# Two long cross attentions: five of thirteen value products leave the end of a step and go behind the next step's first score bank

## Chip, core and metric

The program runs on one core of a Trainium2 chip as one launch. Its time is device time in microseconds (us). The engines of a core are TensorE (PE in the profile, with its weight loads listed apart as PEld), VectorE (DVE), ScalarE (ACT), GpSimd (POOL) and the DMA queues, here issued by SyncE (SP). They run side by side, each in its own program order, and meet at semaphores.

## What is computed

The program is a four-layer network on a latent array of 8 sequences x 64 rows x 256 features, with a context of 8 x 1601 x 256. Each layer is a cross attention, a self attention (or another mixer) and a feed-forward part. The change touches the cross attentions of layers 2 and 3, in which 64 latent rows attend to all 1601 context rows of their sequence, with 16 heads of 16 features:

```python
def _L3_xattn_ref(query, key, value, Wq, bq, Wk, bk, Wv, bv, Wo, bo):
    Q = _split_heads(query @ Wq.T + bq)
    K = _split_heads(key @ Wk.T + bk)
    V = _split_heads(value @ Wv.T + bv)
    scores = jnp.einsum('bhqd,bhkd->bhqk', Q, K) / jnp.sqrt(jnp.float32(HEAD_DIM))
    attn = jax.nn.softmax(scores, axis=-1)
    out = jnp.einsum('bhqk,bhkd->bhqd', attn, V)
    ...
    return out @ Wo.T + bo
x = x + _L2_xattn_ref(_layernorm(x, axis=-1), ctx_1024, ctx_1024, L2_xattn_Wq, L2_xattn_Wo)
...
x = x + _L3_xattn_ref(_layernorm(x, axis=-1), ctx_1024, ctx_1024, L3_xattn_Wq, ...)
```

Layer 2 uses one weight for queries, keys and values and no bias, so its keys are its values.

## The kernel before

Everything is one hand-ordered program: each engine has its own function, and waits on semaphores tie them. The class `Cross` serves both layers (`cross2`, `cross3`). It works in 64 steps, 8 sequences (`b`) times 8 pairs of heads (`j`); `J` numbers the steps. A pair of heads makes 128 rows (2 heads x 64 queries), and the 1601 keys are 13 tiles (`KT`) of 128, the last with 65.

What one step means for each engine, in the order of its queue:

- **TensorE** (`pe`, loop from line 936). It makes the scores of step J in four PSUM banks 0 to 3, two matmuls for each bank (lines 859 and 860); called S0 to S3 here. Between them it handles the step before: the exponentials of step J-1 are transposed in four turns of 4, 4, 4 and 1 tiles, T0 to T3 (line 874). All four turns use PSUM bank 4, so each has to wait until the turn before it was copied out. Then come the products of the turned tiles with the values (line 892), two matmuls per tile and 32 columns of the array each, adding up in bank 6. Between these stand the work for later steps: a block of keys (line 822, bank 7) and of values (line 836 in layer 2, line 843 in layer 3, bank 5). In order: S0, T0, S1, S2, S3, T1, in step j = 1 the row sums of the sequence before (`pe_rows`, line 907), keys, T2, values, products of tiles 0 to 7, T3, products of tiles 8 to 12.
- **ScalarE** copies T0 and T1 out of bank 4 (line 1125), makes three exponentials from the score banks (line 1130), copies the keys (line 1080 or 1082) and the values (line 1104 or 1111), and once per sequence copies bank 6 for the row sums (`act_rows`, line 1135).
- **VectorE** takes the maximum of the four score banks (lines 1186 and 1188), in step 1 the row sums (lines 1198 and 1200), in steps 1 to 4 splits a block of the next sequence's context (`dve_x`, line 1168), and copies T2 and T3 out of bank 4 (line 1194).
- **GpSimd** splits the keys into two parts (lines 1007 and 1011) and casts a block of the next context (`pool_x`, line 991), which VectorE's split needs.

The waits that matter here: the products of tiles 8 to 11 wait for VectorE's copy of T2, those of tile 12 for its copy of T3, and T3 itself for the copy of T2:

```python
elif kt in (8, 12):
    pe.wait_ge(self.pT_dve, 2 * J + kt // 4 - 1)
...
elif c == 3:
    pe.wait_ge(self.pT_dve, 2 * J + 1)
```

A score bank may be overwritten when the exponentials have read it (`exp_done`), and a turn needs those exponentials. The copies of the turned tiles lie in two buffers, for even and for odd steps.

Of the kernel before, what the change touches and what calls it, by code (L numbers as in the profile page):

```python
# [23 lines left out]
B, S, D = 8, 64, 256  # L24
# [6 lines left out]
KT = FULL + 1  # L31
# [34 lines left out]
def program(nc, A, out):  # L66
    with ExitStack() as ctx:
# [57 lines left out]
        def row(name, i=0, w=None):  # L125
            a, full = row_at[name]
            return rows[0:1, a + i:a + i + (w or full)]
# [23 lines left out]
        def bank(i, w=CHUNK, p=P):  # L151
            return ps[0:p, i, 0:w]
# [61 lines left out]
        def ln_pe(pe, s, n, src):  # L214
            pe.wait_ge(stage_done, s)
            for t in range(T):
                pe.wait_ge(ln_norm, 4 * n + t + 1)
                for k in range(K2):
                    ins = pe.transpose(ps[:, 2 * (t // 2) + k, (t % 2) * P:(t % 2 + 1) * P],
                                       src[:, t, k * P:(k + 1) * P], ident)  # L220
                if t % 2:
                    ins.then_inc(ln_turned, 1)
# [33 lines left out]
        def ffn_act(act, h0, func, bias, hidden):  # L256
            for j in range(8):
                act.wait_ge(hid_psum, h0 + j + 1)
                act.activation(hidden[:, j, :], bank(j % 4), func, bias=bias(j)).then_inc(hid_ready, 1)
# [279 lines left out]
        class Local:  # L539
# [24 lines left out]
            def pe_scores(self, pe, g):  # L564
                for jj in range(4 if self.masked else 0):
                    pe.matmul(bank(self.at(4 * g + jj)), ident, self.maskt, start=True, stop=False)
                for b in range(B):
                    for jj in range(4):
                        rows_ = slice(32 * jj, 32 * jj + 32)
                        ins = pe.matmul(ps[:, self.at(4 * g + jj), b * S:(b + 1) * S],  # L570
                                        self.q[rows_, g, b * 2 * S:(b + 1) * 2 * S],
                                        self.k[rows_, g, b * S:(b + 1) * S], start=not self.masked,
                                        stop=(not self.masked or b == B - 1))
                ins.then_inc(self.s_psum, 1)

            def pe_turn(self, pe, p):
                pe.wait_ge(self.normed, 8 * self.order + p + 1)
                for i in range(4):
                    ins = pe.transpose(ps[:, self.at(p), i * P:(i + 1) * P], self.sm[:, p, i * P:(i + 1) * P], ident)
                ins.then_inc(self.pT_psum, 1)  # L580
# [162 lines left out]
        class Cross:  # L743
# [54 lines left out]

            def J(self, b, j):

                return UNITS_OF_FIRST + self.nj * self.U(b) + j
# [46 lines left out]
            def pe_scores(self, pe, b, j, which):  # L848
                J, m, pair = self.J(b, j), j // 4, j % 4
                for c in which:  # L850
                    if J:
                        pe.wait_ge(self.exp_done, 3 * J - 2 + min(c, 2))
                    if pair == 0:
# [8 lines left out]

            def pe_turn(self, pe, J, turns):
                for c in turns:
                    pe.wait_ge(self.exp_done, 3 * J + min(c, 2) + 1)
                    if c in (1, 2):
# [44 lines left out]
            def pe(self, pe, s):  # L911
                W = wp[self.slot]
                pe.wait_ge(stage_done, s)
                pe.wait_ge(wp_loaded[self.slot], 64 * self.loads)
                for quad in range(4):
                    for half in range(2):
                        for k in range(K2):
                            ins = pe.matmul(ps[64 * half:64 * half + 64, quad, :],
                                            W[:, 0, k, quad * 64:(quad + 1) * 64], hT[:, k, :],
                                            start=(k == 0), stop=(k == K2 - 1))  # L920
                    ins.then_inc(self.q_psum, 1)
                pe.wait_ge(self.w_ready, self.order + 1)
                for c in range(4):
                    self.pe_k(pe, 0, 0, c, 4 + c)
                for i in range(3 if self.shared else 4):
                    pe.wait_ge(self.k_kept, 8 * self.U(0) + i + 1)
                    self.pe_v(pe, 0, i, 4 + i)
                pe.wait_ge(self.v_kept, self.nv(0) + 2)
                if not self.shared:
                    self.pe_v(pe, 0, 4, 5)  # L930
                    pe.wait_ge(self.v_kept, self.nv(0) + 4)
                pe.wait_ge(self.q_ready, 4 * self.order + 4)
                for b in range(B):
                    u = self.U(b)
                    for j in range(self.nj):
                        k, v = self.slots(b, j)
                        J = self.J(b, j)
                        later = b or j
                        done = (b if j else b - 1, (j - 1) % self.nj)
                        self.pe_scores(pe, b, j, (0,))  # L940
                        if later:
                            self.pe_turn(pe, J - 1, (0,))
                        self.pe_scores(pe, b, j, (1, 2, 3))
                        if later:
                            self.pe_turn(pe, J - 1, (1,))
                        if j == 1 and b:
                            self.pe_rows(pe, b - 1)
                        if k[0] < B:
                            pe.wait_ge(self.k_kept, 8 * self.U(k[0]) + 4 * k[1] + k[2])
                            self.pe_k(pe, *k, 7)  # L950
                        if later:
                            self.pe_turn(pe, J - 1, (2,))
                        for vb, i in v:
                            if vb < B:
                                pe.wait_ge(self.v_kept, self.nv(vb) + i)
                                self.pe_v(pe, vb, i, 5)
                        if later:
                            self.pe_pv(pe, *done, range(0, 8))
                            self.pe_turn(pe, J - 1, (3,))
                            self.pe_pv(pe, *done, range(8, KT))  # L960
                last = self.J(B, 0)
                self.pe_turn(pe, last - 1, range(4))
                self.pe_pv(pe, B - 1, self.nj - 1, range(KT))
                self.pe_rows(pe, B - 1)
                pe.wait_ge(self.oT_final, self.order + 1)
                for t in range(T):
                    if self.biased:
                        pe.matmul(bank(t, D), one_row, row("bo3"), start=True, stop=False)
                    for k in range(K2):
                        ins = pe.matmul(bank(t, D), self.oT[:, k, t * P:(t + 1) * P], W[:, 3, k, :],  # L970
                                        start=(k == 0 and not self.biased), stop=(k == K2 - 1))
                    ins.then_inc(self.y_ps, 1)
# [164 lines left out]
            def act(self, act, s):  # L1137
                act.wait_ge(stage_done, s)
                for c in range(4):
                    self.act_k(act, 0, 0, c, 4 + c)  # L1140
                    self.act_high(act, c)
                for i in range(3 if self.shared else 5):
                    self.act_v(act, 0, i, (4, 5, 6, 7, 5)[i])
                for b in range(B):
                    for j in range(self.nj):
                        k, v = self.slots(b, j)
                        J = self.J(b, j)
                        if b or j:
                            self.act_turn(act, J - 1)
                        self.act_exp(act, J, 0)  # L1150
                        self.act_exp(act, J, 1)
                        if k[0] < B:
                            self.act_k(act, *k, 7)
                        self.act_exp(act, J, 2)
                        for vb, i in v:
                            if vb < B:
                                self.act_v(act, vb, i, 5)
                        if j == 0 and b:
                            self.act_rows(act, b - 1)
                self.act_turn(act, self.J(B, 0) - 1)  # L1160
                self.act_rows(act, B - 1)

# [1613 lines left out]
```

## Time and profile before

| what | value |
|---|---|
| median of 3 runs | 2755.53 us (2754.73 to 2757.3) |
| profiled execution, its own time | 2754.59 us |
| its span, first to last instruction | 2752.8 us |
| TensorE busy over the span | 2480.7 us, 90% |
| TensorE's share of the chain that ended last | 74% |
| VectorE, ScalarE, GpSimd busy | 54%, 40%, 23% |
| steps of the two cross attentions | 1391 to 1815 us and 2097 to 2577 us |
| products with the values, line 892 | 6656 matmuls, 179.0 us busy |

The two loops take 424 and 480 us of the span. In the timeline of a step every row has a start, a length, and in brackets the idle time of its engine before it with what ended it. Matmuls overlap in the array, so a matmul's listed length is longer than its distance to the next one; this text goes by distances between starts.

### The profile page before, as it was taken

What the parts mean: (1) busy time and instruction counts of PE and PEld (TensorE: products, weight loads), DVE (VectorE), ACT (ScalarE), POOL (GpSimd) and SP (SyncE); (2) the same over time, 40 slices, a digit from 0 to 9 for tenths busy, and PEclk for the clock granted to TensorE, in tenths of its full rate; (3) what the DMA queues carried; (4) which work ended last, traced back from release to release, by engine and by line L of the source; (5) the groups of instructions that cost most, each with busy time, mean ns of one, the idle gap of its engine ahead of it and who ended that gap; (6) DMA issues with size and microseconds to landing.
All of it is one profiled execution on the core that took longest, in us unless ns stands there. A gap on an engine that the chain in (4) does not pass through costs nothing.

```text
span 2752.8 us, 47877 instructions
## 1 busy us (share of the span) xinstructions
PE 2480.7 (90%) x19374; PEld 1866.2 (68%) x19374; DVE 1490.6 (54%) x3039; ACT 1104.0 (40%) x1831; POOL 626.8 (23%) x754
## 2 busy tenths in 40 slices
PE   6999999978898888779989999979998999999678
PEld 3778888645455467458767777757996778777445
DVE  5665564263552646457766555546666555455342
ACT  3333333232322322333255656534443555555421
POOL 1121111000000000110156565500004555555000
PEclk9999999989899889889999999988999999999779
DMA  3000000011001011022110010011211100000232
GB/s 124 25 25 25 25 25 31 19 65 53 22 31 53 0 46 58 24 85 92 48 49 26 29 46 26 2 62 62 92 47 49 49 26 26 26 26 2 84 108 100
DMA packets 74641, 124.72 MB, mean 45 GB/s; under 512 B 5653, under 2 KB 56119, under 8 KB 74424
## 3 DMA queue, kind: packets, MB, share of 16 engines
q1 hardware_dynamic: 74424, 121.66, 13.1%
q8 instruction: 157, 2.57, 0.4%
q14 instruction: 60, 0.48, 0.1%
HBM read 121.12 MB, written 0.52 MB: 44 GB/s over the span
## 4 chain that ended last, share of the span: by engine, by line
PE 74%; DVE 14%; ACT 4%; issue 2%; DVEq 2%; POOL 2%; POOLq 1%; DMA 1%; SPq 0%; ACTq 0%
PE ps L365 8%; PE ps L1417 7%; PE ps L874 7%; PE ps L380 6%; PE ps L1394 5%; PE ps L892 4%; PE ps L859 4%; PE ps L822 3%; PE ps L860 3%; PE ps L843 3%; PE ps L243 2%; PE ps L251 2%; PE ps L1788 2%; PE ps L1405 1%; DVE w_all L1194 1%
## 5 line engine op out<-in xcount | busy, mean ns | idle before, releaser
L1186 DVE TENSOR_REDUCE scratch<-ps 128x1 f32<-128x512 f32 (+1 forms) x512 | 270.5, 570 | 168.9 <-PE ps L860 168.7
L874 PE MATMUL ps<-consts,w_all 128*128 128x128 f32 (+1 forms) x1664 | 278.8, 281 | 38.4 <-DVE w_all L1194 23.4
L1125 ACT ACTIVATE w_all<-ps 128x512 f32<-128x512 f32 x256 | 153.5, 600 | 339.1 <-PE ps L874 339.1
L1130 ACT ACTIVATE w_all<-ps,scratch 128x512 f32<-128x512 f32 (+1 forms) x384 | 257.5, 708 | 6.5 <-DVE scratch L1188 6.5
L874 PEld LDWEIGHTS ps<-consts,w_all 128*128 128x128 f32 (+1 forms) x1664 | 195.5, 140 | 87.1 <-issue 33.3
L365 PE MATMUL ps<-rounded 128*128 128x512 f32 x984 | 240.2, 403 | 7.7 <-issue 5.3
L1194 DVE COPY w_all<-ps 128x512 f32<-128x512 f32 (+1 forms) x256 | 125.2, 489 | 215.7 <-PE ps L874 215.4
L1011 POOL TENSOR_TENSOR rounded<-w_all,rounded 64x512 fp32r<-64x512 f32 x240 | 231.9, 966 | 25.3 <-issue 1.3
L365 PEld LDWEIGHTS ps<-rounded 128*128 128x128 f32 x984 | 189.0, 195 | 51.1 <-DVE rounded L519 5.8
L1417 PE MATMUL ps<-scratch 128*128 128x256 f32 (+2 forms) x896 | 205.4, 383 | 0.0
L859 PE MATMUL ps<-rounded,hT_rounded 128*128 128x512 f32 (+1 forms) x512 | 202.0, 394 | 2.9 <-ACT scratch L1104 2.8
L1007 POOL CAST rounded<-w_all 64x512 fp32r<-64x512 f32 x240 | 127.0, 529 | 328.1 <-ACT w_all L1080 185.7
L1394 PE MATMUL ps<-rounded,wp_rounded 128*128 128x512 f32 (+1 forms) x768 | 187.7, 381 | 2.5 <-ACT scratch L1515 1.4
L1417 PEld LDWEIGHTS ps<-scratch 128*128 128x128 f32 (+2 forms) x896 | 165.0, 190 | 30.4 <-issue 10.6
L822 PE MATMUL ps<-rounded 128*128 128x512 f32 (+1 forms) x768 | 184.3, 377 | 0.0
L380 PE MATMUL ps<-rounded 128*128 128x256 f32 x1368 | 173.0, 286 | 11.2 <-DVE rounded L519 8.1
L380 PEld LDWEIGHTS ps<-rounded 128*128 128x128 f32 x1368 | 169.3, 194 | 17.9 <-DVE rounded L519 9.7
L892 PE MATMUL ps<-w_all,scratch 128*32 128x64 f32 (+1 forms) x6656 | 179.0, 224 | 2.3
L687 POOL MEMSET scratch<- 128x2048 f32 x3 | 5.4, 1805 | 735.6 <-ACTq L212 735.6
L860 PE MATMUL ps<-rounded 128*128 128x512 f32 (+1 forms) x512 | 171.4, 367 | 0.0
L892 PEld LDWEIGHTS ps<-w_all,scratch 128*32 128x32 f32 (+1 forms) x6656 | 117.3, 109 | 58.3 <-DVE w_all L1194 22.6
L1394 PEld LDWEIGHTS ps<-rounded,wp_rounded 128*128 128x128 f32 x768 | 126.8, 192 | 31.4 <-issue 9.9
(369 smaller groups left out, 4158.0 us busy)
## 6 DMA issues: line engine op xcount, KB each, us to landing
scratch<-in_ctxT SPq DMA_DIRECT2D x32, 801.0 KB, 5.7
w<-in_w_l SPq DMA_DIRECT2D x16, 1024.0 KB, 7.6
scratch<-in_ctx SPq DMA_DIRECT2D x24, 512.0 KB, 5.6
w<-in_w_l SPq DMA_DIRECT2D x16, 512.0 KB, 4.2
w<-in_w_l SPq DMA_DIRECT2D x27, 256.0 KB, 3.2
scratch<-in_w_l SPq DMA_DIRECT2D x6, 1024.0 KB, 13.2
w<-in_fc_w SPq DMA_DIRECT2D x8, 512.0 KB, 4.7
w<-in_mproj_w SPq DMA_DIRECT2D x4, 1024.0 KB, 7.7
```

What stands on the lines that cost most here:

```text
L365: ins = pe.matmul(bank(bk), w[ii][:, k, m * P:(m + 1) * P], self.hT[jj][:, k, :], start=(n == 0 and k == 0), stop=(n == 2 and k == K2 - 1))
L380: ins = pe.matmul(bank(4 + t, D), self.hid[ii][:, m, t * P:(t + 1) * P], w2[jj][:, m, :], start=(m == 0 and n == 0), stop=(m == nh - 1 and ...
L822: ins = pe.matmul(bank(into, w), self.w[i][:, k, m * P:(m + 1) * P], self.xT[x_][:, k, a:a + w], start=(n == 0 and k == 0), stop=(n == 2 a ...
L859: pe.matmul(bank(c, w), self.q_all[:, quad, at:at + 2 * S], keys, start=True, stop=False)
L860: pe.matmul(bank(c, w), self.q_low[:, quad, at:at + 2 * S], keys, start=False, stop=True)\
L874: ins = pe.transpose(ps[0:n, 4, i * P:(i + 1) * P], self.p[J % 2][:, kt * P:kt * P + n], ident)
L892: ins = pe.matmul(ps[at:at + 32, 6, j * S:(j + 1) * S], v[0:n, self.v_at(kt, h):self.v_at(kt, h) + 32], pT[0:n, kt, hh * S:(hh + 1) * S], ...
L1011: pool.tensor_tensor(self.stacks[other, 2 * m + half, a:a + w], self.kept[n % 2][rows_, 0:w], own(self.stacks)[rows_, 2 * m + half, a:a + ...
L1130: act.activation(self.p[J % 2][:, a:z], ps[:, 0:4, :].rearrange("p a b -> p (a b)")[:, a:z], ACT.Exp, bias=self.st[:, J % 2:J % 2 + 1]).th ...
L1186: dve.tensor_reduce(part[:, c:c + 1], bank(c, self.WIDTHS[c]), AX.X, ALU.max)
L1394: ins = pe.matmul(bank(c, w), self.q[b % 2][i][:, k, 2 * j * S:(2 * j + 2) * S], self.xT[b % 2][x_][:, k, a:a + w], start=(n == 0 and k == 0),
L1417: ins = pe.matmul(bank(6, D), self.pT[0:n, kt, :], self.m[b % 3][0:n, kt, :], start=(kt == 0), stop=(kt == KT))
```

## The change

On TensorE, the products of tiles 8 to 12 leave the end of their step. They now stand in the step after it, behind its S0 and ahead of T0. The row sums of a sequence need its last products, so the copy of bank 6 (`act_rows`) is written at the head of step 1, where it was at the end of step 0. At the end of a loop the last two steps' rests are done accordingly.

```diff
                         self.pe_scores(pe, b, j, (0,))
+                        if b or j >= 2:
+
+                            self.pe_pv(pe, b if j >= 2 else b - 1, (j - 2) % self.nj, range(8, KT))
                         if later:
                             self.pe_turn(pe, J - 1, (0,))
                         self.pe_scores(pe, b, j, (1, 2, 3))
@@
                         if later:
                             self.pe_pv(pe, *done, range(0, 8))
                             self.pe_turn(pe, J - 1, (3,))
-                            self.pe_pv(pe, *done, range(8, KT))
                 last = self.J(B, 0)
-                self.pe_turn(pe, last - 1, range(4))
+                self.pe_turn(pe, last - 1, (0,))
+                self.pe_pv(pe, B - 1, self.nj - 2, range(8, KT))
+                self.pe_turn(pe, last - 1, (1, 2, 3))
                 self.pe_pv(pe, B - 1, self.nj - 1, range(KT))
@@
+                        if j == 1 and b:
+                            self.act_rows(act, b - 1)
                         if b or j:
                             self.act_turn(act, J - 1)
@@
-                        if j == 0 and b:
-                            self.act_rows(act, b - 1)
```

On TensorE, from T3 at the end of one step to T0 in the next (layer 2, sequence 0 going over to 1). `128x512` is a score matmul, `65x128` is T3, `32x64` a product, `unit_pT_by_dve` VectorE's copies of the turns, `unit_exp_done` the exponentials. Before:

```order
L874 MATMUL ps<-consts,w_all 65x128 [waits unit_pT_by_dve,unit_exp_done]
L892 MATMUL ps<-w_all,scratch 32x64 [waits unit_pT_by_dve,cross_v_kept]
L892 MATMUL ps<-w_all,scratch 32x64 x7
L892 MATMUL ps<-w_all,scratch 32x64 [waits unit_pT_by_dve]
L892 MATMUL ps<-w_all,scratch 32x64
L859 MATMUL ps<-rounded,hT_rounded 128x512 [waits cross_q_blocks,cross_k_low,unit_exp_done]
L860 MATMUL ps<-rounded 128x512
L874 MATMUL ps<-consts,w_all 128x128 [waits unit_pT_by_dve,unit_exp_done]
```

In the changed kernel:

```order
L874 MATMUL ps<-consts,w_all 65x128 [waits unit_pT_by_dve,unit_exp_done]
L859 MATMUL ps<-rounded,hT_rounded 128x512 [waits cross_q_blocks,cross_k_low,unit_exp_done]
L860 MATMUL ps<-rounded 128x512
L892 MATMUL ps<-w_all,scratch 32x64 [waits unit_pT_by_dve,cross_v_kept]
L892 MATMUL ps<-w_all,scratch 32x64 x7
L892 MATMUL ps<-w_all,scratch 32x64 [waits unit_pT_by_dve]
L892 MATMUL ps<-w_all,scratch 32x64
L874 MATMUL ps<-consts,w_all 128x128 [waits unit_pT_by_dve,unit_exp_done]
```

Ten products with their two waits have changed places with two score matmuls; nothing else moved.

On TensorE at the end of a loop, where no step follows, from T3 of the last but one step to T1 of the last. Before:

```order
L874 MATMUL ps<-consts,w_all 65x128 [waits unit_pT_by_dve,unit_exp_done]
L892 MATMUL ps<-w_all,scratch 32x64 [waits unit_pT_by_dve,cross_v_kept]
L892 MATMUL ps<-w_all,scratch 32x64 x7
L892 MATMUL ps<-w_all,scratch 32x64 [waits unit_pT_by_dve]
L892 MATMUL ps<-w_all,scratch 32x64
L874 MATMUL ps<-consts,w_all 128x128 [waits unit_pT_by_dve,unit_exp_done]
L874 MATMUL ps<-consts,w_all 128x128 x3
L874 MATMUL ps<-consts,w_all 128x128 [waits unit_pT_by_act,unit_exp_done]
```

In the changed kernel:

```order
L874 MATMUL ps<-consts,w_all 65x128 [waits unit_pT_by_dve,unit_exp_done]
L874 MATMUL ps<-consts,w_all 128x128 [waits unit_pT_by_dve,unit_exp_done]
L874 MATMUL ps<-consts,w_all 128x128 x3
L892 MATMUL ps<-w_all,scratch 32x64 [waits unit_pT_by_dve,cross_v_kept]
L892 MATMUL ps<-w_all,scratch 32x64 x7
L892 MATMUL ps<-w_all,scratch 32x64 [waits unit_pT_by_dve]
L892 MATMUL ps<-w_all,scratch 32x64
L874 MATMUL ps<-consts,w_all 128x128 [waits unit_pT_by_act,unit_exp_done]
```

Here the ten products have moved from ahead of T0 to behind it. The queues of ScalarE, VectorE, GpSimd and SyncE hold the same instructions in the same order as before: on ScalarE the copy of bank 6 was the last instruction of step 0 and is now the first of step 1.

## Rows read from the trace of the kernel before

**Rows 1.** Both loops: us, busy of PE PEld DVE ACT POOL, clock, DMA share, GB/s.

```profile
1391.00:1815.00 424.00, 401.94 (x5301) 319.49 (x5304) 242.37 (x492) 251.05 (x449) 234.51 (x310) 0.99 0.07 25
2097.00:2577.00 480.00, 454.30 (x5774) 372.31 (x5773) 249.39 (x499) 267.38 (x451) 240.46 (x316) 1.00 0.06 22
```

**Rows 2.** Timeline, one step boundary of layer 2: start us, length us, engine, line.

```profile
1534.95 0.68 ACT L1130 ACTIVATE w_all<-ps,scratch 128x512 f32<-128x512 f32 x1
1534.98 0.60 PE L874 MATMUL ps<-consts,w_all 128*128 128x128 f32 x4
...
1535.42 0.60 PE L836 MATMUL ps<-consts,w_all 128*128 128x128 f32 x4
...
1535.95 0.49 PEld L892 LDWEIGHTS ps<-w_all,scratch 128*32 128x32 f32 x32 [0.17 <-issue]
...
1536.53 0.33 PE L874 MATMUL ps<-consts,w_all 128*65 128x128 f32 x1
...
1536.79 0.27 PEld L892 LDWEIGHTS ps<-w_all,scratch 128*32 128x32 f32 x16
...
1536.89 0.29 DVE L1194 COPY w_all<-ps 65x128 f32<-65x128 f32 x1 [0.58 <-PE ps L874]
1537.23 0.14 PEld L892 LDWEIGHTS ps<-w_all,scratch 65*32 65x32 f32 x4 [0.18 <-DVE w_all L1194]
...
1537.47 0.50 PE L859 MATMUL ps<-rounded,hT_rounded 128*128 128x512 f32 x1
1537.58 0.19 PEld L860 LDWEIGHTS ps<-rounded 128*128 128x128 f32 x1
...
1537.81 0.39 PE L860 MATMUL ps<-rounded 128*128 128x512 f32 x1
...
1538.05 0.60 PE L874 MATMUL ps<-consts,w_all 128*128 128x128 f32 x4
...
1538.40 0.48 PE L859 MATMUL ps<-rounded,hT_rounded 128*128 128x512 f32 x1
...
1538.72 0.39 PE L860 MATMUL ps<-rounded 128*128 128x512 f32 x1
```

**Rows 3.** Line 892 alone: ns min/median/max, then what its engine waited for (us, times).

```profile
L892 PEld LDWEIGHTS ps<-w_all,scratch x6656: 105/109/178, 1401.0 to 2576.7; 128*32 128x32 f32 x180, 65*32 65x32 f32 x16
L892 PE MATMUL ps<-w_all,scratch x6656: 217/218/318, 1401.0 to 2576.8; 128*32 128x64 f32 x180, 65*32 65x64 f32 x16
...
  DVE w_all L1194: 22.6, 126
```

**Rows 4.** Waits of TensorE's matmuls in 1391 to 2580 us: total us, times, longest.

```profile
PE ps L874 <- DVE w_all L1194: 23.4, 55, 2.4
```

**Rows 5.** Timeline, layer 2, from the keys of a step 2 to T3 of step 3.

```profile
1515.85 0.60 ACT L1082 ACTIVATE w_all<-ps 128x512 f32<-128x512 f32 x1
...
1520.67 1.04 POOL L991 CAST rounded<-scratch 128x1024 fp32r<-128x1024 f32 x1 [0.23 <-issue]
...
1521.74 1.23 DVE L1168 TENSOR_TENSOR rounded<-scratch,rounded 128x1024 fp32r<-128x1024 f32 x1 [0.59 <-POOL rounded L991]
...
1523.72 0.29 PE L874 MATMUL ps<-consts,w_all 128*65 128x128 f32 x1 [0.73 <-DVE w_all L1194]
```

**Rows 6.** Timeline, layer 3, in a step 2, up to its T3.

```profile
2181.54 1.04 POOL L991 CAST rounded<-scratch 128x1024 fp32r<-128x1024 f32 x1 [0.23 <-issue]
...
2182.61 1.23 DVE L1168 TENSOR_TENSOR rounded<-scratch,rounded 128x1024 fp32r<-128x1024 f32 x1
...
2184.64 0.29 PE L874 MATMUL ps<-consts,w_all 128*65 128x128 f32 x1 [0.29 <-DVE w_all L1194]
```

**Rows 7.** Timeline of ScalarE, layer 2: the copy of bank 6 between two steps.

```profile
1503.95 0.60 ACT L1135 ACTIVATE x<-ps 128x512 f32<-128x512 f32 x1 [0.56 <-PE ps L892]
```

**Rows 8.** Timeline of TensorE at the end of layer 2's loop: the last T0 and T1.

```profile
1809.95 0.66 PE L874 MATMUL ps<-consts,w_all 128*128 128x128 f32 x4
1811.39 0.63 PE L874 MATMUL ps<-consts,w_all 128*128 128x128 f32 x4 [0.78 <-ACT w_all L1125]
```

## Prediction, made before the changed kernel was run

> **What bounds the kernel now.** I read the windows of the two loops first, then the timeline of one step boundary, then who waits for whom, then the chain into the steps that look different. In the loops TensorE is busy 401.94 of 424 us and 454.30 of 480 us, and its granted clock is 0.99 and 1.00, the upper level; VectorE, ScalarE and GpSimd are busy little over half the time [rows 1]. So a step lasts as long as TensorE's row of work, and only a hole in that row, or a chain that TensorE really waits for, is worth anything. The timeline shows the hole that the change aims at [rows 2]. T3 starts at 1536.53, the products of tiles 8 to 11 begin loading at 1536.79, and their loads end at 1537.06. The four loads of tile 12 begin only at 1537.23, when VectorE's copy of T3 (1536.89, 0.29 long) is there. S0 of the next step comes at 1537.47. This wait is in the records 126 times, 22.6 us in all, always 0.18 [rows 3]: 63 boundaries in each of two loops. TensorE's other wait for the same engine is T3's own, for the copy of T2: 23.4 us, 55 times [rows 4]. That one stays where it is.
>
> **The change part by part.** Both kernels do the same work, so I compare one stretch, from the start of T3 to the start of S1. Before it is 1538.40 - 1536.53 = 1.87 us [rows 2]. After, the order in it is T3, S0, products, T0, S1; its pieces, as distances between starts, come from the same rows.
> - T3 to S0: four transposes ahead of four others take 1535.42 - 1534.98 = 0.44, so one takes 0.11.
> - S0's first matmul to its second: 0.32, as S1 behind T0 shows (1538.40 to 1538.72).
> - S0's second matmul to the products: 0.24 to the next full-width instruction (1537.81 to 1538.05), and a switch to 32-column products on top. No row has that switch behind a score matmul. Behind four transposes it costs 0.53 - 0.44 = 0.09 (1535.42 to 1535.95), behind T3 0.26 - 0.11 = 0.15. I take 0.12, between the two: 0.36.
> - The 20 products with nothing to wait for: 32 of them load in 0.49, one load being 0.109 [rows 3], so one follows another by 0.012; 20 take 0.34. From the end of the loads to T3 it is 1536.53 - 1536.44 = 0.09. Together 0.43.
> - T0 to S1: 0.35 now, with T0's weights loaded ahead during S0. Behind products they are not, and four transposes take up to 0.44. I take 0.41, nearer to the second because T3 behind products shows no load ahead either.
>
> The sum is 0.11 + 0.32 + 0.36 + 0.43 + 0.41 = 1.63, a gain of 0.24 us per boundary. A second way gives the same: the loads of tiles 8 to 12 span 1536.79 to 1537.37, 0.58, where 20 in a row take 0.34. With the low ends (0.09, 0.35) the stretch is 1.54 and the gain 0.33; with the high ends (0.15, 0.44, and 0.34 inside S0 as 1537.47 to 1537.81) it is 1.71 and the gain 0.16.
>
> The moved waits are met by then. Tile 8 starts 0.11 + 0.32 + 0.36 = 0.79 after T3, tile 12 some 0.2 later, and the copy of T3 is done 1537.18 - 1536.53 = 0.65 after it. Behind these waits T0, S1 and all that follows are now queued, where S0 was first; without the cover the 0.24 would be lost again. S0 itself asks for the first exponential of the step before: even the second ended at 1535.63, and S0 would be asked for at 1536.64, 1.0 us later. VectorE gets S0 earlier than before and S1 to S3 in the old rhythm, so its last maximum keeps its distance to S1. No queue of GpSimd, SyncE or VectorE is passed by anything.
>
> The copy of bank 6 (0.60, [rows 7]) stands on ScalarE ahead of T0's copy, as it did. It can start when the last products' results are there, 0.23 + 0.22 [rows 3] = 0.45 after their start; T0's results come 0.43 + 0.60 = 1.03 after it, and the copy ends at about 1.1. I cost it at nothing: T1 stands behind six more score matmuls. Were it exposed in full, it would be 0.60 in each of 14 steps, 8 us.
>
> **Where the gain does not arrive.** In layer 2's step 3 T3 waits 0.73 for the copy of T2. That copy is late because VectorE splits context first (1521.74), and the split waited 0.59 for GpSimd's cast, which hangs on keys copied in step 2 at 1515.85 [rows 5]. This chain crosses one boundary, so the 0.24 saved at that boundary only lengthens the wait. In layer 3 the same holds in step 2: the cast ends at 2182.58 and the split starts at 2182.61, with no slack, and T3 waits behind it [rows 6]. Seven sequences of eight have a next context to cast, so 14 boundaries of 126 gain nothing. At the two loop ends the products move behind T0, into the 0.78 that T1 waits for ScalarE [rows 8]: there the products and the switch into them, 0.43 + 0.12 = 0.55, vanish on top.
>
> Sum: 126 x 0.24 - 14 x 0.24 + 2 x 0.55 = 30.2 - 3.4 + 1.1 = 27.9 us. The profiled execution took 2754.6 us, 0.9 under the median of the runs; 2754.6 - 27.9 = 2726.7, and by the median 2727.6. I say 2727.5. The ends of the gain give 112 x 0.16 + 1.1 = 19.0 and 112 x 0.33 + 1.1 = 38.1, that is 2736.5 and 2717.4.
>
> A rule of the Trainium skill is worth weighing here. First the row: the weight load of S0's second matmul starts at 1537.58, while the first one (1537.47, 0.50 long) is in the array, both over all 128 rows [rows 2]. The Trainium skill, "TensorE: Matmul & The Clock Gate", section "Part 3: Packing small matmuls", says that a weight load overlaps matmuls in flight only when its row group is another one. The trace does not agree; by the rule S0 would follow T3 no faster than the products do now.
>
> **The rivals.**
> - *The copies of T2 are the real bound.* If all 55 boundaries where T3 waits for VectorE [rows 4] gained nothing, 71 x 0.24 + 1.1 = 18.1 remain: 2737.5. For it speaks the chain of rows 5. Against it: in most of those steps the copy follows T2 of its own step, and so comes earlier with it. Chance 0.13.
> - *Weights are not loaded ahead.* S0 comes 0.26 after T3, as the products do now, in place of 0.11. The gain per boundary falls to 0.09: 112 x 0.09 + 1.1 = 11.2, so 2744.3. Against it stands the load at 1537.58. Chance 0.05. (It is the rule just named that would bring this about.)
> - *The wait is traded for an emptying of the array*, that is no change. If a load of products must wait until S0's second matmul has left the array (0.39 long), the products come 0.39 + 0.11 + 0.12 = 0.62 after it and not 0.36. That eats 0.26 of 0.24, and the time stays within 3 us of 2755.5. Against it: products behind transposes start 0.09 after their place. No row has 512 columns ahead of them. Chance 0.07.
> - *Slower: the array empties on both sides.* Besides, T0's load waits for the last product to leave: 0.23 + 0.22 + 0.11 = 0.56 and not 0.43. Then both switches cost 0.39 against 0.24, 126 x 0.15 = 19 us: 2774.5. It turns slower from where the two switches cost 0.28 more than I took. Against it: T3 follows products 0.09 after the end of their loads. Chance 0.06.
> - That the order would not change is excluded: it is read off the program.
>
> **How the numbers follow.** The forecast has 0.69, the rivals 0.13, 0.05, 0.07 and 0.06. A measurement of this kernel tells about 0.2%, 5.5 us, from no change. Faster by more than that: 0.69 + 0.13 + 0.05 = 0.87; within it 0.07; slower 0.06. The range reaches from the low end, 2717, over the first rival to 2743. It leaves out the last three rivals, 0.18, and little else.
>
> **What would show it.** In the changed profile, the wait of line 892's loads for line 1194 should be gone, 126 times. The stretch from T3 to S1 should be near 1.63, with products 0.36 behind S0's second matmul. T3's wait in layer 2's step 3 should grow from 0.73 to about 0.97, and the step after a split in layer 3 should stay as it is. The two loops should last some 14 us less each. I am wrong if the products come more than 0.5 behind S0, if T0 or T1 begins to wait for ScalarE inside the loop, or if the 55 waits of T3 grow by the amount saved.

## The result, and the profile after

The changed kernel takes 2724.15 us (median of 4 runs, 2723.32 to 2724.32), the kernel before 2755.13 (2752.69 to 2757.30). The ratio is 0.989 [0.9878, 0.9902], so it is faster by 31.0 us; 27.9 were forecast. The profiled execution took 2724.0 us. First its page, the span and the busy time of the engines:

```profile
span 2722.2 us, 47877 instructions
...
PE 2449.7 (90%) x19374; PEld 1841.3 (68%) x19374; DVE 1489.9 (55%) x3039; ACT 1103.8 (41%) x1831; POOL 628.7 (23%) x754
```

The span is 30.6 us shorter. Then the windows of the two loops, columns as in [rows 1]:

```profile
1391.00:1800.00 409.00, 386.42 (x5287) 307.12 (x5287) 241.54 (x491) 251.62 (x451) 236.01 (x311) 0.99 0.07 26
2081.00:2549.00 468.00, 439.51 (x5784) 360.28 (x5783) 249.88 (x500) 268.60 (x453) 240.91 (x316) 1.00 0.06 23
```

The clock is the same as in [rows 1], and so is the work of VectorE, ScalarE and GpSimd within 1.5 us. PEld is busy 12 us less in each loop. The windows were laid by eye; I measure a loop from its first T3 to its last, read from the timelines.

| kernel | loop of layer 2 | between the loops | loop of layer 3 | span |
|---|---|---|---|---|
| before | 410.24 | 304.00 | 456.86 | 2752.8 |
| after | 396.35 | 301.07 | 442.28 | 2722.2 |
| difference | -13.9 | -2.9 | -14.6 | -30.6 |

The loops give 28.5 us, and 2.9 lie between them, in code that the change does not touch; they are taken up at the end.

The same step boundary as [rows 2], in the timeline of the changed kernel (layer 2; lines past 940 have moved on by three or four, so VectorE's copy of T2 and T3 is line 1198 now, ScalarE's copies of T0 and T1 line 1129):

```profile
1532.93 0.32 PE L874 MATMUL ps<-consts,w_all 128*65 128x128 f32 x1
1532.99 0.19 PEld L859 LDWEIGHTS ps<-rounded,hT_rounded 128*128 128x128 f32 x1
1533.01 0.48 PE L859 MATMUL ps<-rounded,hT_rounded 128*128 128x512 f32 x1
...
1533.30 0.29 DVE L1198 COPY w_all<-ps 65x128 f32<-65x128 f32 x1 [0.58 <-PE ps L874]
1533.33 0.40 PE L860 MATMUL ps<-rounded 128*128 128x512 f32 x1
1533.66 0.37 PEld L892 LDWEIGHTS ps<-w_all,scratch 128*32 128x32 f32 x20 [0.37 <-ACT scratch L1108]
...
1534.12 0.66 PE L874 MATMUL ps<-consts,w_all 128*128 128x128 f32 x4
...
1534.54 0.48 PE L859 MATMUL ps<-rounded,hT_rounded 128*128 128x512 f32 x1
```

The twenty products now load in one run, 0.37 us, where they loaded in two with a hole between. The records list that hole as 0.18, from the end of one load to the start of the next. By starts it is longer: taken singly, the seventeenth of the twenty loads starts 0.29 after the sixteenth in the kernel before and 0.03 after it in the changed one (medians), a hole of about 0.25. The copy of T3 runs beside S0 and ends at 1533.59, before the first of them starts. From T3 (1532.93) to S1 (1534.54) it is 1.61 us, before 1.87 [rows 2].

Line 892 alone, what its engines waited for (us, times), and below it the one row of TensorE's waits (total us, times, longest) that answers to [rows 4]:

```profile
  issue: 47.6, 180
  ACT scratch L1108: 13.9, 38
```

```profile
PE ps L874 <- DVE w_all L1198: 27.1, 56, 2.4
```

The wait for the copy of T3, 22.6 us in 126 times [rows 3], is no longer listed for line 892. What is listed is idle time of the weight loads behind S0 while TensorE's matmul side is at work: the 0.37 above lies beside S0's two matmuls. It is not time of the step. The total of line 874, which is nearly all T3's wait for the copy of T2, went from 23.4 to 27.1 us.

### The profile page after: what moved, and what is told of

Same layout as the page of the kernel before. It is cut to its first block, busy times and chain, and to the rows that moved or that the text cites. A ratio compares the mean times of both kernels' runs of the same rounds, so it can differ in the third digit from the quotient of the medians.

```text
span 2722.2 us, 47877 instructions
## 1 busy us (share of the span) xinstructions
PE 2449.7 (90%) x19374; PEld 1841.3 (68%) x19374; DVE 1489.9 (55%) x3039; ACT 1103.8 (41%) x1831; POOL 628.7 (23%) x754
## 4 chain that ended last, share of the span: by engine, by line
PE 73%; DVE 14%; ACT 4%; issue 2%; DVEq 2%; POOL 2%; POOLq 1%; DMA 1%; SPq 0%; ACTq 0%
PE ps L365 8%; PE ps L874 7%; PE ps L1421 7%; PE ps L380 6%; PE ps L1398 5%; PE ps L892 3%; PE ps L822 3%; PE ps L860 3%; PE ps L859 3%; PE ps L843 3%; PE ps L243 2%; PE ps L251 2%; PE ps L1792 2%; PE ps L1409 1%; DVE rounded L1172 1%
## 5 line engine op out<-in xcount | busy, mean ns | idle before, releaser
L874 PE MATMUL ps<-consts,w_all 128*128 128x128 f32 (+1 forms) x1664 | 285.9, 285 | 42.0 <-DVE w_all L1198 27.1
L874 PEld LDWEIGHTS ps<-consts,w_all 128*128 128x128 f32 (+1 forms) x1664 | 185.6, 140 | 85.5 <-issue 32.6
L380 PE MATMUL ps<-rounded 128*128 128x256 f32 x1368 | 173.1, 286 | 11.2 <-DVE rounded L519 8.1
L892 PE MATMUL ps<-w_all,scratch 128*32 128x64 f32 (+1 forms) x6656 | 153.2, 224 | 0.0
```

The source lines that it names most:

```text
L380: ins = pe.matmul(bank(4 + t, D), self.hid[ii][:, m, t * P:(t + 1) * P], w2[jj][:, m, :], start=(m == 0 and n == 0), stop=(m == nh - 1 and ...
L874: ins = pe.transpose(ps[0:n, 4, i * P:(i + 1) * P], self.p[J % 2][:, kt * P:kt * P + n], ident)
L892: ins = pe.matmul(ps[at:at + 32, 6, j * S:(j + 1) * S], v[0:n, self.v_at(kt, h):self.v_at(kt, h) + 32], pT[0:n, kt, hh * S:(hh + 1) * S], ...
```

## The experiments

**Is the copy of T3 what TensorE waited for?** One more small VectorE instruction ahead of T3's copy, into space that nobody reads, lengthens the copy. In the kernel before it should cost its length at each boundary, in the changed one nothing.

```diff
                 o, i = self.turned(J, c)
+                if c == 3:
+                    dve.tensor_copy(self.st[0:TAIL, 16:32], i[:, 0, 0:16])
                 dve.tensor_copy(o, i).then_inc(self.pT_dve, 1)
```

In the kernel before:

> The kernel before, with one more small instruction on VectorE: 16 columns of T3 are copied to a spare place ahead of T3's own copy, in all 128 steps. The shortest VectorE row on the page's loop lines is 0.16 us (line 1188), so T3's copy should end some 0.16 us later. Theory (the change saved TensorE's wait for T3's copy): each of 126 boundaries gets 0.16 longer, +20 us, 2775 us. Rival (the gain came from S0's earlier place, which gives VectorE and ScalarE more time): VectorE is idle 43% of the loops, and the kernel stays within 3 us of 2755.

It took 2768.51 us (2764.13 to 2769.43), ratio 1.0045 [1.0029, 1.0062]. In its profiled execution, the lowest of the four, the loops are 9.3 us longer and the span 9.5; the other runs are 3.6 to 5.3 us above it and have no trace. From the timeline, and from TensorE's waits over both loops (total us, times, longest):

```profile
1531.58 0.17 DVE L1195 COPY scratch<-ps 65x16 f32<-65x16 f32 x1 [0.48 <-PE ps L874]
1531.67 0.28 DVE L1196 COPY w_all<-ps 65x128 f32<-65x128 f32 x1
```

```profile
PEld ps L892 <- DVE w_all L1196: 32.9, 126, 0.3
```

The wait rose from 22.6 us [rows 3] to 32.9, by 0.08 in each of 126 boundaries. The instruction is listed with 0.17, but the copy begins 0.09 after it: the two overlap. So the expectation's price, 0.16, was twice what the copy cost. The sign and the place are the theory's: the wait and the loops both grew by what the copy came later.

In the changed kernel:

> The changed kernel with the same extra VectorE instruction ahead of T3's copy. Theory: the copy now ends 0.65 + 0.16 = 0.81 us after T3, and tile 12's loads come 0.92 after it (0.72 for the first product in the changed kernel's timeline, 0.20 for sixteen loads), so it is hidden: 2724 to 2728 us. If the copy of T3 were still on the path, it would be +20 us, 2744.

2725.9 us (2722.2 to 2728.55), ratio to the kernel before 0.9893 [0.9875, 0.9911], and the loops 395.95 and 442.35: unchanged within 0.4 us. The timeline of a boundary:

```profile
1531.97 0.33 PE L874 MATMUL ps<-consts,w_all 128*65 128x128 f32 x1
...
1532.33 0.17 DVE L1199 COPY scratch<-ps 65x16 f32<-65x16 f32 x1 [0.58 <-PE ps L874]
1532.42 0.28 DVE L1200 COPY w_all<-ps 65x128 f32<-65x128 f32 x1
...
1532.69 0.53 PE L892 MATMUL ps<-w_all,scratch 128*32 128x64 f32 x20
```

The copy now ends 0.73 after T3, at 1532.70. Tile 12 is the first to ask for it, and comes 16 x 0.012 = 0.19 after 1532.69. The cover behind S0 is real, with a little to spare.

**Must all five tiles move?** Only tile 12 waited. Here tiles 8 to 11 go back behind T3, and its four products alone stand behind S0.

```diff
-                            self.pe_pv(pe, b if j >= 2 else b - 1, (j - 2) % self.nj, range(8, KT))
+                            self.pe_pv(pe, b if j >= 2 else b - 1, (j - 2) % self.nj, range(12, KT))
...
                             self.pe_turn(pe, J - 1, (3,))
+                            self.pe_pv(pe, *done, range(8, 12))
```

> Only the products of tile 12, the ones that wait for T3's copy, go behind the next step's S0; those of tiles 8 to 11 stay between T3 and S0. The wait is gone as in the change, but the array switches between full width and 32 columns once more per boundary. Theory with the prediction's switch prices (0.09 to 0.15 into the products, 0.09 out of them, weights of S0 not loaded ahead): T3 to S1 is 0.26 + 0.36 + 0.33 + 0.36 + 0.24 + 0.41 = 1.96 to 1.90, against 1.87 before, so 2759 to 2767 us, no gain at all. Rival (only the wait counts, switches are free): 0.18 to 0.28 less per boundary, 2720 to 2733 us.

2761.05 us (median of 10 runs, 2755.58 to 2765.14), ratio 1.0023 [1.0014, 1.0033]: slower than before, as the theory said. TensorE's timeline:

```profile
1542.27 0.33 PE L874 MATMUL ps<-consts,w_all 128*65 128x128 f32 x1
...
1542.53 0.43 PE L892 MATMUL ps<-w_all,scratch 128*32 128x64 f32 x16
...
1542.89 0.50 PE L859 MATMUL ps<-rounded,hT_rounded 128*128 128x512 f32 x1
...
1543.22 0.39 PE L860 MATMUL ps<-rounded 128*128 128x512 f32 x1
...
1543.55 0.30 PE L892 MATMUL ps<-w_all,scratch 65*32 65x64 f32 x4
...
1543.78 0.66 PE L874 MATMUL ps<-consts,w_all 128*128 128x128 f32 x4
...
1544.19 0.48 PE L859 MATMUL ps<-rounded,hT_rounded 128*128 128x512 f32 x1
```

The wait is gone here too. But four products that need 4 x 0.012 = 0.05 of loads take 0.33 + 0.23 from S0's second matmul to T0, where that step took 0.24 [rows 2]; and T0 to S1 takes 0.41 for 0.35. The stretch from T3 to S1 is 1.92 us, 0.05 over the 1.87 of before; times 126 that is 6 us, and the loops grew by 5.4. One more visit to narrow products costs more than the wait did. The change wins because it moves that visit and does not add one.

**Behind S0, or only behind something?** The same products one place later, behind T0.

```diff
                         self.pe_scores(pe, b, j, (0,))
+                        if later:
+                            self.pe_turn(pe, J - 1, (0,))
                         if b or j >= 2:
 
                             self.pe_pv(pe, b if j >= 2 else b - 1, (j - 2) % self.nj, range(8, KT))
-                        if later:
-                            self.pe_turn(pe, J - 1, (0,))
                         self.pe_scores(pe, b, j, (1, 2, 3))
```

> The five tiles' products go one place further, behind S0 and T0, ahead of S1. S0 stands as early as in the changed kernel, the wait for tile 12 is covered even better, and there are as many switches. But T0 uses the same PSUM bank as T3 and needs T3's copy: at the loop's end in the changed kernel T0 comes 0.76 after T3 with a wait of 0.47. Theory (the moved products also cover T0's wait for that bank): T0 would be ready at 0.64 after T3 and is held until about 0.77, and products behind transposes take 0.53 + 0.46, so T3 to S1 is 1.76 against 1.60 in the changed kernel: +20 us, 2744 us. Rival (any place behind S0 is as good): 2724 us.

2752.73 us (10 runs, 2749.82 to 2756.13), ratio 0.9992 [0.9982, 1.0001]: no measurable gain is left in the whole time, where the theory left 10 us; the loops of the profiled execution are 3.0 us shorter than before. The timeline of a step 1:

```profile
1502.00 0.29 PE L874 MATMUL ps<-consts,w_all 128*65 128x128 f32 x1 [0.18 <-DVE w_all L1198]
...
1502.77 0.63 PE L874 MATMUL ps<-consts,w_all 128*128 128x128 f32 x4
...
1503.32 0.53 PE L892 MATMUL ps<-w_all,scratch 128*32 128x64 f32 x20
...
1503.90 0.60 ACT L1139 ACTIVATE x<-ps 128x512 f32<-128x512 f32 x1 [1.45 <-PE ps L892]
...
1504.39 0.59 ACT L1129 ACTIVATE w_all<-ps 128x512 f32<-128x512 f32 x1
...
1505.13 0.63 PE L874 MATMUL ps<-consts,w_all 128*128 128x128 f32 x4
```

Two things are to be seen. T0 uses bank 4, as T3 does, and comes 0.77 after T3, since it has to wait for the same copy: the hole has gone from the products to T0. The stretch from T3 to S1 is 1.79 to 1.82 us there, not 1.60. And in step 1 ScalarE's copy of bank 6 (line 1139) has to wait for these products and holds up T0's copy behind it, so T1 comes 2.36 after T0. That step lasts 7.61 us against 7.22 in the changed kernel. This second price I had not reckoned with. In the changed kernel the products stand ahead of T0 and give the copy of T3 the time that T0 needs.

**Does each loop give its half?** The new order in layer 2 alone:

```diff
-                        if b or j >= 2:
+                        if self.shared and (b or j >= 2):
...
                             self.pe_turn(pe, J - 1, (3,))
+                            if not self.shared:
+                                self.pe_pv(pe, *done, range(8, KT))
```

> The change in the first of the two long cross attentions only (layer 2); layer 3 keeps the old order. Theory (a saving per boundary inside each loop): layer 2's loop gives its 13.7 us as in the changed kernel's trace, layer 3's nothing: 2741 us. If a good part of the gain came from outside the loops, from a higher granted clock in the stage behind layer 2's loop (0.66 and 1.00 in the changed kernel's trace, 0.50 and 0.69 before), the time would be 2 to 3 us lower, 2738.

2742.38 us (2736.45 to 2744.02), ratio 0.9957 [0.9943, 0.9971], beside 2754.27 for the kernel before. The loops last 394.76 and 457.01: layer 2 gained 15.5, layer 3 nothing. Of the 15.5, 1.5 are not the edit's. They lie in one step, the second of the first sequence, from T3 to T3 (columns as in [rows 1]; first the changed kernel, then layer2_only):

```profile
1404.64:1412.32 7.68, 7.68 (x84) 6.06 (x84) 4.38 (x8) 3.36 (x6) 4.03 (x5) 0.78 0.01 2
1404.39:1410.61 6.22, 6.22 (x83) 4.98 (x84) 4.38 (x8) 3.39 (x6) 4.08 (x5) 1.00 0.01 3
```

Both kernels have the same work in the same order there; what the profile shows to differ is the granted clock, 0.78 against 1.00. The kernel before has 0.78 too (7.91 us). So layer 2 gave 14.0, as in the changed kernel, and the gain adds up loop by loop. In behind_t0, tile12_only and double_copy_before this step had 1.00 as well and took 6.42 to 6.54 us; held against the kernel before, their loops look 1.4 to 1.5 us better than their edits make them: behind_t0 gained 1.5 and not 3.0, tile12_only lost 6.8 and not 5.4, and double_copy_before lost 10.7 and not 9.3, of which 1.1 lie at the ends of its two loops, where its clock was at 0.50.

**Where the gain does not arrive: is it GpSimd's queue?** The prediction took 14 boundaries out because T3 there hangs on GpSimd's cast of the next context through VectorE's split. GpSimd makes that cast behind the keys of the step. Here the cast goes first.

```diff
                         k = self.slots(b, j)[0]
+                        if b + 1 < B and j < 4:
+                            self.pool_x(pool, b + 1, j)
                         if k[0] < B:
                             self.pool_k(pool, *k)
-                        if b + 1 < B and j < 4:
-                            self.pool_x(pool, b + 1, j)
```

On the changed kernel:

> The changed kernel, and on GpSimd the cast of the next context stands ahead of the split of the keys in each step, not behind it. The cast then ends some 5 us earlier. Theory (in 14 boundaries the saving only lengthened T3's wait, because that chain runs over GpSimd's cast and VectorE's split): T3's wait falls from 0.99 to about 0.2 in layer 2's step 3 and from 0.52 to 0.29 in layer 3's step 2, 7 x 0.8 + 7 x 0.23 = 7 us, 2717 us. Rival (T3 waits there for VectorE's own queue, whatever GpSimd does): 2724 us.

2710.13 us (2707.16 to 2718.09), ratio 0.9844 [0.9824, 0.9865]; that is 14 us under the changed kernel, more than the 7 expected. The timeline up to T3 in layer 2's step 3, to be held against [rows 5], and TensorE's wait for VectorE's copies:

```profile
1507.92 1.17 POOL L995 CAST rounded<-scratch 128x1024 fp32r<-128x1024 f32 x1 [0.81 <-PE ps L822]
...
1513.10 1.22 DVE L1172 TENSOR_TENSOR rounded<-scratch,rounded 128x1024 fp32r<-128x1024 f32 x1
...
1515.06 0.29 PE L874 MATMUL ps<-consts,w_all 128*65 128x128 f32 x1
```

```profile
PE ps L874 <- DVE w_all L1198: 16.0, 49, 0.9
```

The cast is over 4 us before the split, the split waits for nothing, and T3 has no wait at all, where it had 0.73 before and 0.99 in the changed kernel. So not only the lost saving came back but the wait itself went: step 3 of layer 2 fell from 6.80 to 5.89 us, step 2 of layer 3 from 6.34 to 6.11, and in the first sequence from 7.04 to 6.10. In the loops that makes 8.2 + 3.0 = 11.2 us; the rest lies outside them. Of the 8.2, 1.5 are again the clock in the second step of layer 2's first sequence (7.68 to 6.20, as in layer2_only); whether the early cast, which takes a wait of 2.36 us from the T3 ahead of that step, helped to keep the clock up is not shown, since layer2_only had that wait (2.28) and kept it too. The expectation counted the lost saving and part of the wait.

The same swap on the kernel before shows what it is worth without the change:

> The kernel before with the same swap on GpSimd alone. Theory: T3's wait falls from 0.73 to 0.2 in layer 2's step 3, and hardly in layer 3: 7 x 0.53 = 4 us, about 1 more in layer 3's first sequence, 2750 us. Together with the run above it shows what the change's own saving was in the 14 boundaries: 3 to 4 us that were lost in the changed kernel should come back (a difference of 34 us between the two kernels with the swap, against 31 without). Rival: no change, 2755 us.

2745.25 us (2743.1 to 2749.12), ratio 0.9967 [0.9955, 0.998]; 9.0 under the 2754.27 of the kernel before, where 4 to 5 were expected, and 6.2 in the loops. With the cast first, the change itself is worth 2745.25 - 2710.13 = 35.1 us, without it 31.0; in the loops 33.5 against 28.5. That is what the 14 boundaries had kept back: 3.4 us by the prediction, some 4 to 5 by these pairs.

**The other half of that chain.** VectorE makes the split ahead of the copies of T2 and T3. Here it goes behind them, on the changed kernel:

```diff
-                        if 1 <= j <= 4 and b + 1 < B:
-                            self.dve_x(dve, b + 1, j - 1)
                         if b or j:
                             for c in (2, 3):
                                 self.dve_turn(dve, J - 1, c)
+                        if 1 <= j <= 4 and b + 1 < B:
+                            self.dve_x(dve, b + 1, j - 1)
```

> The changed kernel, and VectorE's split of the next context stands behind its copies of T2 and T3, not ahead of them. T2's copy then hangs neither on GpSimd's cast nor on the split. Theory: T3's wait goes from 0.21 and 0.99 to at most 0.1 in layer 2's steps 1 and 3, and from 0.65 and 0.52 to 0.29 in layer 3's steps 1 and 2; VectorE's maximum of S0 comes later but has 1.0 us of slack on ScalarE's side: 7 x (0.1 + 0.9) + 7 x (0.36 + 0.23) = 11 us, 2713 us. Rival (the late split delays the maxima, and with them the exponentials and S0 of the next step): what is saved at T3 is lost at the exponentials, 2724 us or more.

2716.38 us (2713.65 to 2718.35), ratio 0.9862 [0.9846, 0.9878]: between the theory's 2713 and the rival's 2724. Step 3 of layer 2 fell to 5.77 us, but step 4 rose from 6.17 to 6.71. The timeline from step 3 into step 4:

```profile
1518.15 1.04 POOL L995 CAST rounded<-scratch 128x1024 fp32r<-128x1024 f32 x1 [0.23 <-issue]
...
1519.45 1.21 DVE L1172 TENSOR_TENSOR rounded<-scratch,rounded 128x1024 fp32r<-128x1024 f32 x1
...
1520.58 2.07 DVE L1190 TENSOR_REDUCE scratch<-ps 128x1 f32<-128x512 f32 x4
```

The split is still short of the late cast and now stands ahead of the four maxima of step 4, which begin as it ends. The wait moved from T2's copy to the maxima. So both halves together:

> The changed kernel with both of the last edits: GpSimd casts the next context ahead of the keys' split, and VectorE splits it behind its copies of T2 and T3. In the run with the split moved alone, step 4 of layer 2 took 6.71 us against 6.16, because the split in step 3 waited for the cast and held back the maximum of step 4's S0; with the early cast this should go. Expected by the steps of the two traces: against the early cast alone 0.27 + 0.12 less per sequence in layer 2's steps 1 and 3 and 0.36 less in layer 3's step 1, seven sequences each: 5.3 us less, 2705 us. If the two edits hinder each other, 2710 to 2716 us.

2709.22 us (2703.05 to 2710.35), ratio 0.9832 [0.9818, 0.9845], the lowest median here, though its interval overlaps that of cast_first, and not the 2705 expected. Its loops last 385.80 and 437.10 us, 4.5 less than with the early cast alone; step 4 is back at 6.11, and TensorE's wait for VectorE's copies is down to 12.4 us in 43 times. The median fell by 0.9 only, since the part between the loops was 303.7 us here and 299.65 there, which neither edit touches.

**The changed kernel once more**, for that part between the loops:

> The changed kernel once more, beside the run above on the same chip: 2724 us, 31 us under the kernel before. Of these, 28 to 29 us lie in the two loops; the stretch between the loops, which the change leaves alone, was 299.6 to 304.4 us in the traces so far, with no order in it, and should come out anywhere in that band.

2727.14 us (2722.93 to 2730.52), ratio 0.9901 [0.9888, 0.9915]. Its loops are 396.18 and 442.30, within 0.2 of the first time. Between them it took 304.14 us, the kernel before 304.00, the first look at the changed kernel 301.07. So the 2.9 us are no effect of the change; the last section shows what differed there.

## Why the prediction was right, and where it was not

**The bound and the mechanism** were right. TensorE's row of work set the step, the wait for the copy of T3 was a hole in it, and it went from all 126 boundaries. double_copy_before and double_copy_after show it from both sides.

**The price of a boundary** was a little too small: 0.24 forecast, 0.26 measured (median of the stretch from T3 to S1 over the 124 boundaries inside the loops, 1.86 before and 1.60 after). Piece by piece at 1532.93, forecast first: T3 to S0 0.11 and 0.08; S0's two matmuls 0.32 and 0.32; S0's second matmul to the products 0.36 and 0.33; products to T0 0.43 and 0.46; T0 to S1 0.41 and 0.42. The sum is 1.63 and 1.61, so near in part by luck: the first and the third piece were 0.03 too long, the fourth 0.03 too short. The value chosen between two distant rows, the switch into products behind a score matmul, came out at 0.33 - 0.24 = 0.09, the lower of the two ends that gave 0.12.

**The boundaries that gain nothing** were named rightly. T3 in layer 2's step 3 and in layer 3's step 2, in the timelines after:

```profile
1520.58 0.29 PE L874 MATMUL ps<-consts,w_all 128*65 128x128 f32 x1 [0.99 <-DVE w_all L1198]
```

```profile
2166.46 0.29 PE L874 MATMUL ps<-consts,w_all 128*65 128x128 f32 x1 [0.51 <-DVE w_all L1198]
```

The first waited 0.73 before [rows 5] and was forecast at 0.97, the second 0.29 [rows 6]. All of T3's waits grew from 23.4 to 27.0 us; 14 times 0.26 is 3.6. (The row of 27.1 counts two waits of T0, 0.47 each, at the ends of the loops, and lacks one of T3, 0.81, that the records put down to ScalarE.) From T3 to T3 the steps went as follows (median over the sequences, us; step j is the one that ends with that T3):

| step | 1 | 2 | 3 | 4 | 5 | 6 | 7 | 0 | gain of a sequence |
|---|---|---|---|---|---|---|---|---|---|
| layer 2 before | 7.49 | 6.46 | 6.84 | 6.35 | 6.44 | 6.47 | 6.04 | 6.39 | |
| layer 2 after | 7.22 | 6.23 | 6.80 | 6.17 | 6.18 | 6.21 | 5.77 | 6.13 | 1.77 |
| layer 3 before | 7.52 | 6.39 | 7.01 | 7.43 | 7.44 | 7.45 | 7.01 | 9.05 | |
| layer 3 after | 7.24 | 6.34 | 6.78 | 7.20 | 7.17 | 7.20 | 6.75 | 8.79 | 1.83 |

Eight sequences make 14.2 and 14.6 us, and the loops gave 13.9 and 14.6. The lost steps, 3 in layer 2 and 2 in layer 3, gained only 0.04 and 0.05; the steps after them gained 0.18 and 0.23, and all others 0.23 to 0.28. cast_first shows the cause.

**The ends of the loops were the step that failed.** The prediction let the products and the switch, 0.55 at each end, vanish in T1's wait for ScalarE, on top of the 0.24. TensorE at the end of layer 2's loop, before and then after (the rows of T0 and T1 before are [rows 8]):

```profile
1809.05 0.29 PE L874 MATMUL ps<-consts,w_all 128*65 128x128 f32 x1 [0.29 <-DVE w_all L1194]
```

```profile
1795.91 0.29 PE L874 MATMUL ps<-consts,w_all 128*65 128x128 f32 x1 [0.29 <-DVE w_all L1198]
1796.67 0.63 PE L874 MATMUL ps<-consts,w_all 128*128 128x128 f32 x4 [0.47 <-DVE w_all L1198]
1797.23 0.53 PE L892 MATMUL ps<-w_all,scratch 128*32 128x64 f32 x20
1798.08 0.63 PE L874 MATMUL ps<-consts,w_all 128*128 128x128 f32 x4 [0.32 <-ACT w_all L1129]
```

With the products gone from between T3 and T0, T0 asks for bank 4 at once and waits 0.47 for the copy of T3. From T3 to T1 it is 2.17 us after and 2.34 before: 0.17 gained, not 0.24 + 0.55 = 0.79. Nor was T1's wait for ScalarE free room: it is for the copy of T0, and T1 comes 1.44 after T0 before [rows 8] and 1.41 after, so that T1 gains little more than T0 does. The products had covered T0's wait as well as filling their own place; the prediction asked who would wait for the products, and not what T0 needs once they are gone. behind_t0 shows the same wait inside the loop, where it costs nearly the whole gain. At two ends the error is 2 x 0.62 = 1.2 us, and the larger price of a boundary outweighs it: that the sum came out near is in part luck, two errors against each other.

**The sum** was 27.9, the loops gave 28.5. The other 2.5 us up to the 31.0 of the medians were not foreseen, and changed_again does not have them: its loops are 28.6 us under those of before, its median 25.9 under the 2753.03 of the kernel before beside it. Between two executions of one and the same kernel the part between the loops alone differs by 3.1 us.

**The rivals.** The copies of T2 bound only the steps behind the late split: steps in which T3 waits 0.18 to 0.29 for them gained in full, such as step 0 of layer 2, and so did step 1 of layer 3, where T3 waits 0.65 before and after. Weights are loaded ahead: S0's load starts at 1532.99, 0.06 after T3, and S0 follows T3 by 0.08. The rule that the prediction quoted from the Trainium skill, "TensorE: Matmul & The Clock Gate", section "Part 3: Packing small matmuls", would have had it wait, and the trace does not agree. (Another sentence of that section lets a load into the background weight buffer go ahead of matmuls in flight, which the trace would fit.) The prices of an emptying array did not come: 0.33 going in and 0.46 coming out, not 0.62 and 0.56.

## What to carry to other kernels

Before a block of work is moved away from a wait, list every wait that the block covers where it stands, the next user of the same buffer among them; the new place has to cover those too. Move it whole: in tile12_only one more visit to narrow matmuls cost a little more than the wait that it removed. A saving ends at the steps that another chain holds: find that chain in the timeline of the steps that kept their length, and cut it next (here an earlier cast and a later split, 15.7 us more in the loops, 1.5 of them the clock in one step).

## What the runs showed of the hardware

- Two VectorE copies back to back overlap: the second starts 0.09 us after one that is listed with 0.17. A listed length is no price; the distance between starts is.
- T3 to S0, the same two instructions, is mostly 0.08 us in the changed kernel when T3 came without a listed wait (61 of 73 boundaries), 0.05 after waits of 0.18 to 0.81 (41 of 42) and 0.12 after waits of 0.98 to 1.00 (7 of 7), but 0.05 again after one of 1.23. What sets it was not tried.
- Behind the loop of layer 2, TensorE's granted clock differs from execution to execution of what is there the same program. Two windows in that place of the kernel before, the two that answer to them in the changed kernel, and in the changed kernel's second execution, changed_again (columns as in [rows 1]):

```profile
1830.00:1835.00 5.00, 4.45 (x12) 2.50 (x11) 1.27 (x4) 1.02 (x4) 1.80 (x1) 0.50 1.00 359
1835.00:1840.00 5.00, 5.00 (x10) 2.03 (x9) 0.69 (x1) 1.26 (x2) 0.00 (x0) 0.69 0.86 296
```

```profile
1816.50:1821.50 5.00, 4.44 (x12) 2.14 (x12) 1.23 (x4) 1.07 (x4) 1.80 (x1) 0.66 0.98 342
1821.50:1826.00 4.50, 4.50 (x12) 1.94 (x11) 0.69 (x1) 2.29 (x4) 0.00 (x0) 1.00 0.96 331
```

```profile
1818.90:1823.90 5.00, 4.44 (x11) 2.50 (x11) 1.47 (x4) 1.22 (x4) 1.81 (x1) 0.50 1.02 373
1823.90:1828.40 4.50, 4.50 (x8) 1.92 (x7) 0.39 (x1) 1.27 (x2) 0.00 (x0) 0.62 0.97 331
```

The kernel before stays at 0.50 (1.2 GHz) and then 0.69; the changed one has 0.66 and then 1.00 (2.4 GHz) in one execution, and 0.50 and then 0.62 in the other. Over all the kernels run here the part between the loops took 299.6 to 304.4 us, with no order by kernel but one by this clock: in the 5 us that begin 20.6 after the last T3 of layer 2 it was 1.00 in the four executions of 299.6 to 301.2 us, 0.89 to 0.97 in the three of 301.7 to 302.6, and 0.65 to 0.69 in the five of 303.7 to 304.4. A gain of a few us is therefore better read in the loops than in the whole time, and in the loops step by step, since the first sequence of layer 2 can hold such a difference too (1.5 us, layer2_only). What sets the clock there was not tried.
